# Routed top-k stage: the descent's rescaling, the GELU passes and the heavy products in another order

## The diff under test

The scale change is prepared beside the steps: at steps 9, 18, 27 and 36 the sum goes to a column of its own, ScalarE takes its logarithm and a scale factor, GpSimd moves the bound and subtracts it from a copy of the scores in SBUF, and ScalarE exponentiates into a second buffer, which VectorE takes up four steps later. The clipped sum is now min(sum x 1/144, raised), with the sum broadcast as a tensor operand and 1/144 as an immediate; only at the four switches is the scalar a column. Three GELU passes (light, heavy 0 and 1) come after the last rescaling and two (heavy 2 and 3) after the last logarithm and the weights' Exp. The heavy products run chunk by chunk into bank 1, on top of the bias, and the transposes of the keys stand before those of heavy 1, 2 and 3.

```diff
-        PHASES = [len(part) for part in np.array_split(np.arange(ITERS - 1), -(-(ITERS - 1) // PHASE))]
-        PHASE_ENDS = [sum(PHASES[:p + 1]) - 1 for p in range(len(PHASES))]
+        REFERENCES, LAG = (9, 18, 27, 36), 4
+        SWITCHES = tuple(n + LAG for n in REFERENCES)
+        GELU_ORDER, GELUS_BEFORE = (4, 0, 1, 2, 3), 3
+        sum_after = lambda n: column(REFERENCE if n in REFERENCES else SUM)
+        assert all(b - a <= PHASE for a, b in zip((0, *REFERENCES), (*SWITCHES, ITERS - 1)))
...
-                n = 0
-                for p, m in enumerate(PHASES):
-                    done("exp", p)
-                    for t in range(m):
-                        if t:
-                            done("descent_step", 2 * n - 1)
-                        eng.scalar_tensor_tensor(out=quad_clipped, in0=quad_raised, scalar=column(SUM) if t else 2.0 ** 30, in1=one_in_k[:, :], op0=ALU.min, op1=ALU.mult,
-                                                 accum_out=column(PART)).then_inc(signals["descent_step"], 1)
-                        done("descent_step", 2 * n)
-                        eng.tensor_reduce(column(SUM), column(PART).broadcast_to([128, QUAD]), AX.X, ALU.add, apply_transpose=True).then_inc(signals["descent_step"], 1)
-                        n += 1
-                    done("log", p)
-                    eng.tensor_scalar(column(BOUND), column(LOG), column(BOUND), OFFSET, ALU.add, ALU.subtract).then_inc(signals["descent_bound"], 1)
-                    if p + 1 < len(PHASES):
-                        self.less(eng, done, p + 1)
-                done("descent_bound", len(PHASES) + 1)
+                p = 0
+                for n in range(ITERS - 1):
+                    factor, before_ = 1.0 / FETCH, sum_after(n).broadcast_to([128, COLUMNS])
+                    if n == 0:
+                        before_ = opening_sum[:, :]
+                        done("exp", 0)
+                    else:
+                        done("descent_step", 2 * n - 1)
+                    if n in SWITCHES:
+
+                        p += 1
+                        factor = column(RESCALE)
+                        done("rescale", p - 1)
+                        done("exp", p)
+                    eng.scalar_tensor_tensor(out=quad_clipped, in0=before_, scalar=factor, in1=quad_raised(p), op0=ALU.mult, op1=ALU.min, accum_out=column(PART))\
+                        .then_inc(signals["descent_step"], 1)
+                    done("descent_step", 2 * n)
+                    eng.tensor_reduce(sum_after(n + 1), column(PART).broadcast_to([128, QUAD]), AX.X, ALU.add, apply_transpose=True).then_inc(signals["descent_step"], 1)
+                done("log", len(REFERENCES))
+                eng.tensor_scalar(column(BOUND), column(LOG), column(BOUND), OFFSET, ALU.add, ALU.subtract).then_inc(signals["descent_bound"], 1)
+                done("descent_bound", len(REFERENCES) + 2)
...
+                done("down", 1)
                 for k in range(TILES):
-                    ins = eng.scalar_tensor_tensor(out=x[:, k, :], in0=P[:, 6, 128 * k:128 * k + 128], scalar=ranks[:, SCALE, k:k + 1], in1=x[:, k, :],
+                    ins = eng.scalar_tensor_tensor(out=x[:, k, :], in0=P[:, 1, 128 * k:128 * k + 128], scalar=ranks[:, SCALE, k:k + 1], in1=x[:, k, :],
                                                    op0=ALU.mult, op1=ALU.add)
                 ins.then_inc(slot_free, TILES)
 
             def scalar(self, eng, run, base):
                 done = self.waits(eng)
                 eng.preload_act_table_set("natural_log_exp_and_others")
-                for p in range(len(PHASES)):
+                def raise_(p):
                     done("descent_less", p)
-                    eng.activation(quad_raised, quad_less, ACT.Exp, bias=descent_offset[:, :]).then_inc(signals["exp"], 1)
-                    if p == 1:
-                        for c, n in enumerate(RPART):
-                            done("gated", c)
-                            eng.activation(routed_hidden(c, n), P[0:n, 3 + c, :], ACT.Gelu, bias=fb1[0:n, c:c + 1]).then_inc(signals["gelu"], 1)
-                        eng.preload_act_table_set("natural_log_exp_and_others")
-                    done("descent_step", 2 * PHASE_ENDS[p] + 1)
-                    eng.activation(column(LOG), column(SUM), ACT.Ln).then_inc(signals["log"], 1)
+                    eng.activation(quad_raised(p), quad_less, ACT.Exp, bias=descent_offset[:, :]).then_inc(signals["exp"], 1)
+
+                def gelu(c):
+                    n = RPART[c]
+                    done("gated", c)
+                    eng.activation(routed_hidden(c, n), P[0:n, 3 + c, :], ACT.Gelu, bias=fb1[0:n, c:c + 1]).then_inc(signals["gelu"], 1)
+
+                raise_(0)
+                eng.activation(kept_scores, quad_scores, ACT.Copy).then_inc(signals["quad_kept"], 1)
+                for p, n in enumerate(REFERENCES):
+                    done("descent_step", 2 * n - 1)
+                    eng.activation(column(LOG), column(REFERENCE), ACT.Ln).then_inc(signals["log"], 1)
+                    done("log", p)
+                    eng.activation(column(RESCALE), column(LOG), ACT.Exp, scale=-1.0, bias=descent_offset[:, :]).then_inc(signals["rescale"], 1)
+                    raise_(p + 1)
+                for c in GELU_ORDER[:GELUS_BEFORE]:
+                    gelu(c)
+                eng.preload_act_table_set("natural_log_exp_and_others")
+                done("descent_step", 2 * (ITERS - 1) - 1)
+                eng.activation(column(LOG), column(SUM), ACT.Ln).then_inc(signals["log"], 1)
                 done("routed_key", 0)
                 eng.activation(ranks[:, WEIGHT, :], ranks[:, KEY, :], ACT.Exp).then_inc(signals["routed_weight"], 1)
+                for c in GELU_ORDER[GELUS_BEFORE:]:
+                    gelu(c)
 
             def pool(self, eng, run, base):
-                pass
+                done = self.waits(eng)
+                done("quad_kept", 0)
+                for p in range(len(REFERENCES)):
+                    done("log", p)
+                    eng.tensor_scalar(column(BOUND), column(LOG), column(BOUND), OFFSET, ALU.add, ALU.subtract).then_inc(signals["descent_bound"], 1)
+                    self.less(eng, done, p + 1, kept_scores)
 
             def tensor(self, eng, run, base):
                 done = self.waits(eng)
@@ -1494,20 +1523,24 @@
 
                 for c in range(5):
                     eng.matmul(P[:, 3 + c, :], fw1[:, 128 * c:128 * c + 128], feedT[:, 0, :], start=True, stop=True).then_inc(signals["gated"], 1)
+                token_block = lambda c, n, b: rcv(0, "u")[0:n, 512 * c + 128 * b:512 * c + 128 * b + 128]
+                heavy = lambda b: P[:, 1, 128 * b:128 * b + 128]
+                eng.matmul(P[:, 1, :], ones_row[:, :], each(fb2[:, :], TILES), start=True, stop=True)
                 done("ones", 0)
-                done("gelu", 4)
-                for b in range(TILES):
-                    u = lambda c, n: rcv(0, "u")[0:n, 512 * c + 128 * b:512 * c + 128 * b + 128]
-                    eng.matmul(P[:, 7, 128 * b:128 * b + 128], u(4, LIGHT + 1), fw2[0:LIGHT + 1, 4, :], start=True, stop=True)
-                    heavy = P[:, 6, 128 * b:128 * b + 128]
-                    for c in range(4):
-                        eng.matmul(heavy, u(c, 128), fw2[:, c, :], start=c == 0, stop=False)
-                    ins = eng.matmul(heavy, ones_row[:, :], fb2[:, :], start=False, stop=True)
-                ins.then_inc(signals["down"], 1)
-                done("routed_key", 0)
-                for j in range(TILES):
-                    ins = eng.transpose(P[:, 2, 128 * j:128 * j + 128], ranks[:, KEY, j:j + 1].broadcast_to([128, 128]), eye)
-                ins.then_inc(signals["routed_row"], 1)
+                for n, c in enumerate(GELU_ORDER):
+                    if n == GELUS_BEFORE - 1:
+                        done("routed_key", 0)
+                        for j in range(TILES):
+                            ins = eng.transpose(P[:, 2, 128 * j:128 * j + 128], ranks[:, KEY, j:j + 1].broadcast_to([128, 128]), eye)
+                        ins.then_inc(signals["routed_row"], 1)
+                    done("gelu", n)
+                    for b in range(TILES):
+                        if c == 4:
+                            ins = eng.matmul(P[:, 7, 128 * b:128 * b + 128], token_block(4, LIGHT + 1, b), fw2[0:LIGHT + 1, 4, :], start=True, stop=True)
+                        else:
+                            ins = eng.matmul(heavy(b), token_block(c, 128, b), fw2[:, c, :], start=False, stop=True, skip_group_check=True)
+                    if c == 4 or n == len(GELU_ORDER) - 1:
+                        ins.then_inc(signals["down"], 1)
 
 
 
@@ -1819,8 +1852,8 @@
         @block.gpsimd
         def _(eng):
             eng.memset(zero[:, :], 0.0)
-            eng.memset(descent_offset[:, :], OFFSET)
-            eng.memset(one_in_k[:, :], 1.0 / FETCH)
```

(27 more changed lines are left out.)

## The computation

```python
def coor_descent(s, n_iters, k, eps):          # n_iters 50, k = 144, eps = 1
    logk = jnp.log(k)
    a, b = 0, -s
    for _ in range(n_iters):
        a = eps * (logk - logsumexp((s + b) / eps))
        b = -relu(s + a)
    return exp((s + a + b) / eps)
light_out = feedforward(x, gamma_l, w1_l, b1_l, w2_l, b2_l)      # hidden 64
s = einsum('bnd,d->bn', x, routing_token)
scores = coor_descent(s, 50, 144, 1.0)
selected_scores, selected_indices = top_k(scores, 128)
routed_out = feedforward(x[selected_indices], gamma_h, w1_h, b1_h, w2_h, b2_h)   # hidden 512
return light_out + zeros.at[selected_indices].set(routed_out)
# feedforward: rmsnorm, w1, exact GELU, w2
```

## Where the time went without the edit

| | before |
|---|---|
| runs | 801.7, 804.5, 835.1 us |
| the profiled execution | 800.9 us, its slowest core's span 799.1 us |
| cores' spans | 791.6 to 799.1 us |
| descent steps, two stages | 98 pairs, start 542.1 to 789.7 us |
| their two operations | clipped sum 235 ns (175 ns with an immediate), reduction 211 ns |
| table load of ScalarE | 1.28 us each, at 549.97 and 554.26 in the first routed stage |
| five GELU passes of 128x512 | 2.98 us, from 551.27 |
| rescaled Exp 128x16, logarithm 128x1 | 0.31 us, 0.20 us |
| granted TensorE clock, 758.0 to 796.4 us | 0.59 |

### Profiler output for the unedited kernel

One profiled execution on the slowest core, in us unless ns is written; L12 is line 12 of the kernel. 1 busy time (PEld: TensorE's weight loads), 2 busy tenths in 40 slices (PEclk: granted clock), 3 DMA queues, 4 the chain that ended last, 5 costly groups with the idle time before them and its releaser, 6 DMA issues.

```text
span 799.1 us, 18297 instructions; the slowest of 8 cores (791.6 to 799.1 us)
## 1 busy us (share of the span) xinstructions
PE 562.3 (70%) x7464; PEld 430.0 (54%) x7476; DVE 542.1 (68%) x1487; ACT 311.3 (39%) x835; POOL 181.3 (23%) x190
## 2 busy tenths in 40 slices
PE   3899856776687566786668489956446788888164
PEld 2799823572367233573357246743346777777043
DVE  4897569985986439965986657758848813412787
ACT  2232245644655024744564357643014433212130
POOL 3473342204320125213330100010004220221100
PEclk9899867798879658899899869986567755555565
DMA  7540000000000000000000000000000000000000
GB/s 191 152 114 1 1 1 0 1 2 0 1 2 1 0 0 1 1 2 0 1 3 1 0 1 2 2 1 0 0 1 1 3 4 5 5 5 4 1 0 14
DMA packets 12602, 10.50 MB, mean 13 GB/s; under 512 B 6519, under 2 KB 11238, under 8 KB 12390
## 3 DMA queue, kind: packets, MB, share of 16 engines
q1 hardware_dynamic: 12518, 9.33, 4.3%
HBM read 9.06 MB, written 0.26 MB: 12 GB/s over the span
## 4 chain that ended last, share of the span: by engine, by line
PE 43%; DVE 39%; issue 8%; ACT 7%; POOL 1%; DMA 1%; SPq 0%; DVEq 0%; POOLq 0%; ACTq 0%
PE P L1738 8%; PE P L474 5%; PE P L1734 4%; ACT arena L744 3%; PE P L1719 3%; DVE arena L1435 3%; PE P L1326 3%; PE P L1339 3%; DVE bound L1438 3%; PE P L883 3%; DVE small L609 2%; DVE arena L604 2%; DVE arena L630 2%; DVE small L640 2%; DVE arena L603 2%
## 5 line engine op out<-in xcount | busy, mean ns | idle before, releaser
L1738 PE MATMUL P<-arena 32*32 32x17 f32 x3840 | 67.5, 208 | 15.1 <-issue 15.1
L1738 PEld LDWEIGHTS P<-arena 32*32 32x32 f32 x3840 | 58.4, 144 | 19.2 <-issue 17.5
L474 PE MATMUL P<-arena 128*128 128x128 f32 (+1 forms) x448 | 53.5, 277 | 5.0 <-issue 3.1
L474 PEld LDWEIGHTS P<-arena 128*128 128x128 f32 x448 | 51.7, 192 | 6.8 <-issue 4.7
L231 POOL TENSOR_TENSOR small<-small,minus_half 128x4 f32<-128x4 f32 x11 | 11.1, 1009 | 186.3 <-DVE small L942 178.1
L1682 ACT ACTIVATE arena<-P 128x136 f32<-128x136 f32 x60 | 17.3, 289 | 88.7 <-PE P L1738 88.7
L744 ACT ACTIVATE arena<-P,small 128x128 f32<-128x128 f32 x128 | 45.0, 382 | 5.4 <-DVE small L640 5.2
L1046 PE MATMUL P<-masks,arena 128*128 128x128 f32 x40 | 10.2, 404 | 39.8 <-DVE arena L948 16.0
L1734 PE MATMUL P<-arena,masks 128*128 128x8 f32 x120 | 33.6, 353 | 6.2 <-ACT arena L1682 4.8
L460 POOL TENSOR_TENSOR arena<-arena,masks 128x512 f32<-128x512 f32 x24 | 31.6, 1325 | 27.8 <-PE P L474 21.2
L1256 ACT ACTIVATE arena<-P,small 128x128 f32<-128x128 f32 (+3 forms) x64 | 30.2, 525 | 17.2 <-DVE small L1183 17.1
(11 more groups left out here) (321 smaller groups left out, 1560.1 us busy)
## 6 DMA issues: line engine op xcount, KB each, us to landing
wqkv<-in_L_ffn_wqkv SPq DMA_DIRECT2D x1, 1536.0 KB
gwa<-in_gates_a SPq DMA_DIRECT2D x1, 1088.0 KB, 5.7
turnt<-in_rope SPq DMA_DIRECT2D x2, 512.0 KB, 6.8
masks<-in_masks SPq DMA_DIRECT2D x1, 960.0 KB, 6.9
w<-in_L_ffn_w SPq DMA_DIRECT2D x1, 682.0 KB
wwo<-in_L_ffn_wo SPq DMA_DIRECT2D x1, 512.0 KB
fw<-in_routed_w SPq DMA_DIRECT2D x1, 320.0 KB
x<-in_x SPq DMA_DIRECT2D x1, 256.0 KB, 2.9
```

What stands on the lines that cost most here:

```text
L474: ins = eng.matmul(out_[:, n * h:n * h + n], lhs[:, 128 * h:128 * h + 128], rhs[:, n * h:n * h + n], start=True, stop=True)
L1738: ins = eng.matmul(bank_[rows, b], g_turned[rows, g % TURNED_SLOTS, at, place - 1], g_prefix[rows, TILE_BLOCKS * j + b, place - 1], start= ...
```

## Expected

VectorE's descent of 49 dependent steps was taken to bound the kernel in both routed stages. The terms summed as 804.5 - 12.0 (descent) + 4.0 (tail) + 0.3 (scan) = 796.8 us, range 791 to 803.

## On the chip

New time over old: 0.987, so faster.

The change made the kernel faster: 798.0 us median of 20 runs against 805.2 us for the kernel before, also 20; ratio 0.987 (95% interval 0.984 to 0.990), that is 10.4 us of 805.2. The ratio leaves out, on both sides, the runs in which a die had a lower granted clock and took longer; the medians do not, and the profiled execution of the kernel after is such a run.

A forecast was written before the change was run, and what follows sets the result against it.

The forecast's parts named there:

- the descent's gain of 12.0 us: VectorE's descent in both routed stages: 6.0 us a stage, all on the path, 12.0 in two.
- three rescaling gaps of 1.09 us a stage: VectorE's descent: the change removes three phase-change gaps of 1.09 us per stage, 3.3 us.
- 41 more of its 49 steps become 0.065 us shorter: VectorE's descent: 41 more of the 49 steps take an immediate scalar, 0.065 us less each, 2.7 us a stage.
- The new scale arrives in time: Scale switches in the descent: logarithm, two GpSimd operations, Exp and hand-overs take 1.3 us, within four steps' 1.86 us.
- three GELU passes and two table loads just fit: ScalarE from last reference to last logarithm: 5.7 us of work in 13 steps lasting 6.0 us.
- The way to a slower kernel: Small GpSimd operations take 1.0 us, not 0.28; eight switches each wait about 1 us; time about 808 us.
- 2.0 us of new wait a stage: Tail after the keys: twelve f32 products behind the transposes, mostly at low clock, add 2.0 us a stage, 4.0 in two.
- 0.3 us for GELU's table left in place: Scan: GELU's table left in place may cost one load, 0 to 1.3 us, taken as 0.3.

## Looking back

### Why the prediction was right, and where it missed

**Outcome.** Forecast were 796.8 us from a base of 804.5, a gain of 7.7 us, within 2%. Measured were 798.0 us and a ratio of 0.987 (0.984 to 0.990), 10.4 us with an interval of 7.7 to 13.0. So the forecast gain lies at the very edge of the interval; that 796.8 and 798.0 are so near each other is partly luck, as is that two of its errors, a tail too dear and a scan too cheap, have opposite signs. The main cause is the shorter descent on VectorE, 49 dependent steps in each of two stages: it went from 31.47 to 25.73 us, 11.5 us in both stages.

**What bounds the kernel, and the descent's gain of 12.0 us: right.** It was said that the descent is all path, that three rescaling gaps of 1.09 us a stage leave it, and that 41 more of its 49 steps become 0.065 us shorter, as their scalar is an immediate. Both parts were taken apart on the chip. With only the immediate put into the old kernel, the time was 0.992 of before (0.989 to 0.995) and the descent 2.77 us shorter a stage, with gaps of 1.10 us still there. With only the lag of four steps between a reference and its switch taken out of the new kernel, so that each switch waits for its scale, the time rose to 1.004 (1.002 to 1.007), and the descent by 6.2 us a stage, 1.54 a switch. The gain is therefore two parts of nearly one size: 2.8 us a stage for the immediate and 3.0 for the overlap (28.70 to 25.73), the latter after paying 0.06 us at each of four switches. Taking the lag out costs twice these 3.0 us because it puts back four waits of 1.54 us where the old kernel had three of 1.10.

**The new scale arrives in time: right.** The forecast gave the preparation of a new scale 1.3 us of the 1.86 that four steps last. From the end of the reference's sum to the end of Exp it took 1.4 us, with GpSimd at 0.31 and 0.36 us an operation instead of 0.28, and 0.37 to 0.47 us to spare at a switch. The forecast that three GELU passes and two table loads just fit before the last logarithm was right as well: on core 3, in the second stage, the second load ended at 775.50 and the logarithm started at 775.75, and ScalarE had 0.23 to 0.26 us to spare there in all sixteen stages. The way to a slower kernel, GpSimd operations of 1.0 us, did not come about.

**The step that missed: 2.0 us of new wait a stage for the heavy products behind the keys.** It was 0.27 us: the tail, from the operation that makes the keys to the first add of the heavy output, went from 4.53 to 4.80 us. The forecast laid the burst, four transposes and twelve products of two records each, behind the keys at the rate of the low clock nearly to its end, and did not count what TensorE does just before it. But in the new order the GELU passes come late, and the eight products fed by them last until the keys arrive: TensorE had worked without a gap since 3.3 us before the key. In the twelve stages read, the granted clock rose from 0.50 (1.2 GHz) between 0.9 and 3.1 us after the key's operation, in eleven to 1.00 (2.4 GHz) and in one to 0.81, and the 24 records took 3.4 to 3.8 us, where the 1.91 us for eight records at the low clock make an estimate of 5.5. Four kernels that differ in what TensorE did before the keys bear it out. Without a gap before the transposes the tail is 4.80 us; with a gap of 0.5 us, made by reading 1/144 from a column of SBUF instead of an immediate, which slows the steps, 5.03; with 1.3 us, made by taking out the lag, 5.96; with 2.2 us, made by leaving out six of the eight early products with the descent unchanged, 5.79. With this last gap the new wait would thus have been 1.3 us and not 2.0; an idle time as long as the 4.8 us of the old kernel was not run. The Trainium skill, page "TensorE: Matmul & The Clock Gate", section "What's actually happening", says that how many matmuls run at the low clock varies from one run to the next of the same kernel. What the trace has is the like within one execution, a spread of 0.9 to 3.1 us between cores and stages; no run here shows it from one execution to the next.

**The smaller miss: 0.3 us for GELU's table left in place.** With the last GELU passes moved to the end of the stage, the scan's first Exp is preceded by a table load of 1.28 us that stands behind its wait, and VectorE was idle for 1.19 us there, where it had not been before. The 0 to 1.3 us given for it held it, the term was too small by 0.9. The Trainium skill, page "ScalarE: Activation LUTs", section "Step-by-step: what each stage is for", says that the compiler places such a load right before the activation that needs it; the trace agrees: the load starts at 590.05, when the wait ends, and Exp follows it.

**The sum again.** 11.5 for the descent, less 2 x 0.27 for the tail and 1.2 for the scan, is 9.8 us, against 10.4 measured with an interval of 7.7 to 13.0 us. The forecast's 7.7 was low by 3.5 for the tail, and high by 0.5 for the descent and 0.9 for the scan. One thing stays open: the new kernel with 1/144 in a column instead of an immediate came out at 0.992 (0.989 to 0.994), some 3 us faster than its stages sum to. The stretch between the two routed stages differs by 2.0 us between two profiled executions whose code is the same there (178.7 and 180.7), so the rows do not settle it.

### What to carry to other kernels

In a chain of many short dependent steps, look at each operand's kind: here an immediate instead of a column for the scalar took 0.06 us off a step of 0.53, 2.8 us a stage, nearly as much as the 3.0 us gained by moving the rescalings to engines that stood idle. A preparation that must be ready k steps later can go to other engines as long as its own chain (1.4 us here) is shorter than k steps (1.86). When products are moved to a place behind an event, ask what TensorE did just before it, and when a ScalarE function is moved to the end of a stage, ask which table the next stage wants and whether its load will stand behind a wait.

### What the runs showed of the hardware

- The clipped sum of 128x16 f32 with accumulator takes 235 ns with its scalar in a column and 175 ns with an immediate, whether the other tensor operand is a whole tile or a broadcast column.
- The tail is longer with a gap of TensorE before the burst than without (5.03, 5.96 and 5.79 us with 0.5, 1.3 and 2.2 us, 4.80 without), but its length does not follow the gap alone, as the kernel with 2.2 us also had fewer products before it, and one stage does not foretell the next: with a gap of 0.5 us, in the new kernel with 1/144 in a column, nine stages of sixteen had the clock up within 2.8 us of the key's operation and a tail of 4.64 to 4.90 us, the seven others only after 3.5 to 4.5 us and a tail of 5.23 to 5.73.
- ScalarE shows the like: at 128x1 the logarithm, without a column for its bias, took 203 ns, and Exp with one 294. These are two functions, and no run has one of them both ways. The Trainium skill, page "ScalarE: Activation LUTs", section "What ACT_TABLE_LOAD costs", gives about 93 ns for each such operand; the trace agrees, with 91.
- GpSimd's operations of a tensor with a column took 0.31 us at 128x1 and 0.36 at 128x16, between steps of VectorE that went on at 0.46 us.
